# The expert stage of a one-core transformer layer: its loop over batches written out

## The edit

The loop over batches becomes a Python loop, so that every batch from 2 to 13 has its own instructions on PE, DVE, ACT and POOL, and the batch number in every wait and address is a constant. SyncE's loop over the stores and loads of `h` is written out in the same way. Nothing else differs: the same operations stand in the same order.

```diff
             run(-1, 1, False, True, True)
             run(0, 0, True, True, True)
             run(1, 1, True, True, True)
-            with eng.Fori(1, B // 2 - 1) as i:
-                run(2 * i, 0, True, True, True)
-                run(2 * i + 1, 1, True, True, True)
+            for b in range(2, B - 2):
+                run(b, b % 2, True, True, True)
             run(B - 2, 0, True, True, False)
             run(B - 1, 1, True, False, False)
...
             step(-2, True, False)
             step(-1, True, False)
-            with sp.Fori(0, B - 3) as b:
+            for b in range(0, B - 3):
                 step(b, True, True)
             for b in range(B - 3, B):
                 step(b, False, b + 1 < B)
```

## The program it belongs to

```python
h = concatenate([einsum('bhid,oi,od->bho', x, weighted_sum, weight), txt], axis=1)
h = h + attention(layernorm(h))
x = layernorm(h)                                  # the expert stage begins here
w = softmax(where(mask > 0, relu(logits), -inf))  # logits = normalised x @ sim - sigmoid(gates)
q = einsum('ne,neh->nh', w, einsum('nc,ech->neh', x, q_proj))   # k and v alike
attn = softmax(q @ k.T / sqrt(128))
o = attn @ v
out = h + einsum('enh,ehc->nc', einsum('ne,nh->enh', w, o), o_proj)
```

## Where the time went without the edit

| | us |
|---|---|
| time, median of 3 runs (3796.15 to 3812.09) | 3808.94 |
| the profiled execution's own span | 3805.8 |
| PE busy in it | 3539.8 (93%) |
| DVE busy in it | 2879.6 (76%) |
| ACT busy in it | 973.9 (26%) |
| POOL busy in it | 731.4 (19%) |

### Profiler output for the unedited kernel

One profiled execution on the slowest core, in us unless ns is written; L12 is line 12 of the kernel. 1 busy time (PEld: TensorE's weight loads), 2 busy tenths in 40 slices (PEclk: granted clock), 3 DMA queues, 4 the chain that ended last, 5 costly groups with the idle time before them and its releaser, 6 DMA issues.

```text
span 3805.8 us, 70861 instructions
## 1 busy us (share of the span) xinstructions
PE 3539.8 (93%) x24532; PEld 2949.4 (77%) x24532; DVE 2879.6 (76%) x6401; ACT 973.9 (26%) x1442; POOL 731.4 (19%) x908
## 2 busy tenths in 40 slices
PE   6888849999999999689999999999999999999997
PEld 6888824555555555489999989999999999999995
DVE  7677568888888888367787777778777777877776
ACT  2444405555555556311101100100110010011001
POOL 2434433333333333220000000000000000000000
PEclk9999959999999999789999999999999999999999
DMA  5555443434444442120000000000000000000000
GB/s 187 198 195 186 157 135 82 105 96 99 95 98 95 99 93 62 45 87 1 22 13 17 15 22 8 15 22 8 22 15 22 8 15 22 8 22 15 15 1 21
DMA packets 99495, 232.56 MB, mean 61 GB/s; under 512 B 13329, under 2 KB 53905, under 8 KB 99153
## 3 DMA queue, kind: packets, MB, share of 16 engines
q1 hardware_dynamic: 99152, 228.00, 20.6%
HBM read 153.59 MB, written 74.38 MB: 60 GB/s over the span
## 4 chain that ended last, share of the span: by engine, by line
PE 52%; DVE 4%; issue 2%; DMA 1%; DVEq 0%; ACT 0%; POOL 0%; POOLq 0%; SPq 0%
PE c_q_ps L1456 11%; PE c_q_ps L1458 11%; PE c_q_ps L1457 11%; PE c_y_ps L1507 4%; PE c_y_ps L1508 3%; PE c_y_ps L1509 3%; PE c_y_ps L1491 2%; PE c_y_ps L1486 1%; DVE c_h_res L1430 1%; PE c_x_ps L1476 1%; PE c_x_ps L1477 1%; PE c_x_ps L1478 1%; PE c_x_ps L1529 1%; PE c_x_ps L1528 1%; PE c_x_ps L1518 1%
## 5 line engine op out<-in xcount | busy, mean ns | idle before, releaser
L1456 PE MATMUL c_q_ps<-c_p_hi,c_xt_hi 128*128 128x384 f32 x2560 | 896.3, 350 | 33.1 <-issue 14.6
L1458 PE MATMUL c_q_ps<-c_p_hi,c_xt_lo 128*128 128x384 f32 x2560 | 875.9, 342 | 0.0
L1457 PE MATMUL c_q_ps<-c_p_lo,c_xt_hi 128*128 128x384 f32 x2560 | 873.0, 341 | 0.0
L713 DVE TENSOR_REDUCE b_neg_max<-b_mx_ps 128x1 f32<-128x512 f32 (+3 forms) x1536 | 685.3, 484 | 117.2 <-PE b_mx_ps L814 79.7
L680 ACT ACTIVATE b_ex<-b_st_ps 128x1024 f32<-128x1024 f32 (+1 forms) x512 | 496.6, 971 | 458.7 <-PE b_st_ps L834 448.0
L1456 PEld LDWEIGHTS c_q_ps<-c_p_hi,c_xt_hi 128*128 128x128 f32 x2560 | 490.4, 192 | 72.3 <-issue 20.1
L811 PE MATMUL b_mx_ps<-b_ks,b_qs 96*128 96x512 bf16 (+3 forms) x1536 | 428.6, 317 | 90.1 <-DVE b_consts_bf L706 29.7
L1457 PEld LDWEIGHTS c_q_ps<-c_p_lo,c_xt_hi 128*128 128x128 f32 x2560 | 490.6, 192 | 25.5
L1458 PEld LDWEIGHTS c_q_ps<-c_p_hi,c_xt_lo 128*128 128x128 f32 x2560 | 490.0, 191 | 0.0
L1280 DVE SCALAR_TENSOR_TENSOR c_qkv<-c_q_ps,c_w,c_qkv 128x384 f32<-128x384 f32 x560 | 345.4, 617 | 117.6 <-PE c_q_ps L1458 103.7
L1280 DVE SCALAR_TENSOR_TENSOR c_qkv_odd<-c_q_ps,c_w,c_qkv_odd 128x384 f32<-128x384 f32 x560 | 345.1, 616 | 109.9 <-PE c_q_ps L1458 101.4
(11 more groups left out here) (181 smaller groups left out, 5565.3 us busy)
## 6 DMA issues: line engine op xcount, KB each, us to landing
a_x_in<-x_t SPq DMA_DIRECT2D x16, 2048.0 KB, 9.5
s_pieces<-a_pieces SPq DMA_DIRECT2D x16, 1920.0 KB, 7.5
b_qs<-s_pieces SPq DMA_DIRECT2D x64, 240.0 KB
b_ks<-s_pieces SPq DMA_DIRECT2D x64, 240.0 KB
s_h<-a_h SPq DMA_DIRECT2D x16, 640.0 KB, 10.3
s_v<-a_v_out SPq DMA_DIRECT2D x16, 640.0 KB, 3.4
b_qs<-s_pieces SPq DMA_DIRECT2D x64, 160.0 KB
b_ks<-s_pieces SPq DMA_DIRECT2D x64, 160.0 KB
```

What stands on the lines that cost most here:

```text
L713: last = nc.vector.tensor_reduce(neg_max[:, g % 2, j, to:to + 1], mx_bank[:, unit % 2, col:col + k1 - k0], AX.X, ALU.max, negate=True)
L1456: nc.tensor.matmul(dst, xt_hi[:, s, c, rows], p_hi[:, c, e], start=(c == 0), stop=False)
L1457: nc.tensor.matmul(dst, xt_hi[:, s, c, rows], p_lo[:, c, e], start=False, stop=False)
L1458: last = nc.tensor.matmul(dst, xt_lo[:, s, c, rows], p_hi[:, c, e], start=False, stop=(c == NC - 1))
```

## Expected

The prediction took TensorE (PE) to bound the expert stage. From 3808.9 us it subtracted 20 for back edges, 8.5 for register arithmetic and 4 for the clock, giving about 3777 us, range 3756 to 3799.

## Timing with the edit

Run time went down by 0.98%.

| | before | after |
|---|---|---|
| median time, us | 3805.45 (3796.15 to 3812.09, 4 runs) | 3767.77 (3762.27 to 3770.07, 4 runs) |
| ratio | | 0.9902, 95% interval 0.9884 to 0.9919 |
| span of the profiled execution, us | 3805.8 | 3768.3 |
| instructions in it | 70,861 | 66,141 |

What follows compares the result with a forecast made beforehand.

Steps and rivals of the forecast that it cites:

- Step 1: Expert stage: PE is busy for the whole window in most stretches, so only what stops PE or slows its clock counts.
- Step 2: Loop's five back edges: PE idles on issue, then the clock dips; about 4 us each, 20 us; none at entry or exit.
- Step 3: Router stretch, VectorE leading: register arithmetic ahead of waits costs 0.7 us a batch, 8 to 9 us over 12 batches.
- Step 4: Longer written-out stream: instruction fetching expected to keep up, as the batch already written out runs with PE full.
- Step 5: Loop batches at 34.0 us, clock 0.95, against 32.4 at 1.00: steadier issue may keep the clock; 4 us counted of 16.
- The strongest way to the other side: Fetching falls behind: 12 batches each pay an edge-sized pause, 48 us against 28.5 saved, about 3828 us; slower: chance 0.05.

## Afterwards

### Why the prediction was right, and where it missed

The forecast was 3777 us with 3756 to 3799 as the range, and 3767.8 us was measured. Direction, place and mechanism held; one term of the sum was too small.

Of the 9.2 us between forecast and measurement, 3.5 lie in the starting point: the sum began at 3808.9 us, and the median of the kernel before came to 3805.45 us with one more execution. Another 3.7 are the small term, the clock; the rest is about 1 us in the other two terms and rounding.

**The main cause.** A batch is worked off in five tiles of 128 rows, and the loop took two batches a turn. Over half of the gain, 20.95 of 37.4 us in the twelve batches that had been a loop, is the first tile of the batch, which held the loop's back edge (the jump to its start) in five of them. At each of the five edges TensorE stood idle for 2.4 to 3.3 us and then ran for a while at the lower clock, so an edge cost about 4 us. Shown by dose: with the loop jumping back once instead of five times, and its waits still computed from a register, the same tiles fell by 16.1 us in sum, 4.0 us for each edge that was left out, and the kernel took 3785.3 us. Shown by place: with TensorE's stream alone written out, 18.2 of the 20.95 us came back, although all other engines still looped. The median fell by 24 us there; what goes beyond 18.2 lies outside these twelve batches, in stretches that the two kernels have in common.

**Step 1: TensorE bounds the stage, so only its pauses and its clock count.** Right. The tiles where TensorE was full without a pause and at full clock (the second and third of each batch) took 588.5 us before and after.

**Step 2: five back edges at 4 us, 20 us; none at entry or exit.** Right: 20.3 us in the five tiles, by their excess over 20.6 us. A loop that is entered and left without turning round cost nothing (3769.3 us with it, 3767.8 us without). What the step left open is why a jump costs so much. A jump on TensorE to an instruction just executed cost nothing that shows: with five such jumps put into the changed kernel it took 3768.9 us, with no pause. A jump back to the start of a body of two batches costs 3 us, and one over six batches also 3 us. Over these batches the looping kernel brought in 1.96 MB of instructions and the written-out one 1.43 MB, so a turn of the loop fetched its code again. The trace shows the jump and the fetch together. TensorE's five taken branches last 3.37 to 4.35 us, and so does the one over six batches (3.97 us); matmuls already issued cover about the first 1.3 us of each. In all six a fetch of 16 KB on the instruction queue begins 1.0 to 1.6 us after the branch and ends 1.35 to 1.46 us before the branch does. That the pause is the wait for this fetch fits all of these numbers, though no run took the fetch away alone. The Trainium skill, in "Runtime: NRT & Kernel Launch", section "Instruction fetch mechanics", says that prefetch is sequential and that a taken branch whose target lies outside the two instruction pages at hand has to wait for a fetch. The near and far jumps here agree with it: no pause and about 3 us of pause.

**Step 3: register arithmetic ahead of waits (their values were computed from the batch number), 0.7 us a batch in the tile where VectorE does the routing, 8 to 9 us.** Right: 8.8 us. With VectorE's stream alone written out that tile fell by 8.8 us in sum; with TensorE's alone it did not move (348.2 us before, 348.3 us). The prediction did not see that VectorE's loop also lengthened the tile with the edge: VectorE alone recovered 8.45 us there, though most of this overlaps with TensorE's own 18.2. VectorE's jump has a pause of its own: the next instruction after it comes 2.7 to 2.8 us later, while TensorE mostly stands at its own jump.

**Step 4: fetching keeps up with the longer stream.** Right. No wait on issue is left on TensorE in the written-out batches. The strongest way to the other side, a pause in each of the twelve batches and 3828 us, did not happen.

**Step 5: a few microseconds from a steadier clock.** This is the step that failed: it was sized at 4 us, and 7.7 us came. Its reason was wrong as well. The clock does not hold because issue is steadier. After the 30 small routing matmuls of each batch the clock either falls to its lower level (1.2 of 2.4 GHz) for some 3 us, which costs a step of 1.55 us, or does not. Now and then it falls twice. Ten such steps fell in the twelve batches before, five after. When the changed kernel was made longer by 1.04 us of TensorE work in each batch, with no loop and no computed wait, ten steps came back. So steady issue does not keep the clock, and a longer batch alone is enough to lose it more often. Counted in one execution of each kernel, three written-out kernels with batches of 130.3 us lost 5 to 6 steps in twelve, and there the falls came mostly at every third batch. Four kernels with a loop, and the one with batches of 131.3 us, lost 10 to 12. The length of the single batch does not settle it, though: with VectorE's stream alone written out, the seven batches without an edge took 130.2 us, apart from the steps, and still lost 6. So the period of the batches has a part in how often the clock falls, and by what rule is open. The saving of edges and arithmetic shortened the batch, and with it came this second saving.

The windows of 2 us around one fall of the clock in the kernel before show what TensorE did ahead of it (stretch, us, busy time of PE, PEld, DVE, ACT and POOL, clock, DMA share, GB/s):

```profile
2212.50:2214.50 2.00, 2.00 (x19) 1.91 (x18) 1.41 (x3) 0.00 (x0) 0.00 (x0) 1.00 0.00 0
2214.50:2216.50 2.00, 2.00 (x19) 2.00 (x19) 0.16 (x1) 0.00 (x0) 0.00 (x0) 1.00 0.00 0
2216.50:2218.50 2.00, 2.00 (x7) 1.81 (x7) 1.52 (x7) 0.27 (x1) 0.00 (x0) 0.53 0.00 0
2218.50:2220.50 2.00, 2.00 (x9) 1.90 (x8) 1.00 (x3) 0.00 (x0) 0.00 (x0) 0.62 0.00 0
2220.50:2222.50 2.00, 2.00 (x12) 1.82 (x11) 1.50 (x3) 0.00 (x0) 0.00 (x0) 1.00 0.00 0
```

The engine counts as busy throughout, with 19 matmuls, most of them small, in each of the first two windows; the granted clock then drops to 0.53 and is back at 1.00 in the window that begins at 2220.50. Why a given batch falls and another does not stays open.

### What to carry to other kernels

A loop whose body is long on an engine costs that engine a pause per turn: here about 3 us on TensorE and VectorE, with bodies of over a thousand instructions, and 0.1 to 0.2 us on GpSimd and ScalarE, with bodies of under a hundred. On the engine that is full, price it from its "issue" waits, add the time at the lower clock behind them, and multiply by the number of turns, as fewer turns with a longer body save most of it without writing all of it out (two turns instead of six saved 16.1 of 20.95 us). Waits computed from a register cost time only on the engine that leads in that stretch, here VectorE in one tile of five. When a change shortens the period of a pipelined stage, look at the granted clock after each run of small matmuls: how often it falls can change with the period, and a time that looks like noise can then belong to the change.

### What the runs showed of the hardware that was not expected

A taken jump on TensorE to an instruction just executed did not show in the time at all (five of them, 3768.9 us against 3767.8 us), while a jump back over two batches of code paused it for 2.4 to 3.3 us, and one over six batches for 3.0 us as well. The pause starts late: TensorE went on with matmuls already issued for about the first 1.3 us of a branch that the trace gives as 3.37 to 4.35 us. GpSimd and ScalarE jumped back over the same two batches, in 50 and 90 records, and went on after 0.1 and 0.2 us.

Adding 1.04 us of TensorE work to each of twelve batches, 12.5 us in all, cost 19.9 us by the medians (3787.71 against 3767.77): about 7.8 us, by the profiles, are five more steps of the clock after the routing matmuls.
